# A convolution, attention and spectral kernel: the last attention tiles placed inside the first spectral images, and the score's last step split in two

**Profiler page.** How to read it: one execution, slowest core, us unless ns; L and a number is a source line. 1 busy time by engine, 2 the same in 40 slices (tenths; PEclk the granted TensorE clock), 3 DMA queues, 4 the chain that set the end, 5 groups by cost and what they waited for, 6 DMA issues and landing times.

```text
span 26081.8 us, 438710 instructions
## 1 busy us (share of the span) xinstructions
PE 21378.2 (82%) x168343; PEld 7352.2 (28%) x168474; DVE 21110.4 (81%) x17833; ACT 20805.1 (80%) x20197; POOL 19593.1 (75%) x17886
## 2 busy tenths in 40 slices
PE   7778888888888888888888888888888765699999
PEld 1212222222222222222222222222222211377777
DVE  9999999999999999999999999999999700111111
ACT  8879999999999999999999999999998999400000
POOL 8999999999999999999999999999999600000000
PEclk9999999999999999999999999999999988899999
DMA  0000000000000000000000000000000000100000
GB/s 9 1 2 2 2 4 2 4 2 4 2 4 2 4 2 4 2 4 2 4 2 4 2 4 2 4 2 4 2 3 2 3 1 1 30 6 6 6 6 5
DMA packets 170813, 99.08 MB, mean 4 GB/s; under 512 B 137774, under 2 KB 155950, under 8 KB 168654
## 3 DMA queue, kind: packets, MB, share of 16 engines
q1 hardware_dynamic: 168302, 69.85, 1.2%
q0 software_dynamic: 352, 0.07, 0.0%
HBM read 44.66 MB, written 16.86 MB: 2 GB/s over the span
## 4 chain that ended last, share of the span: by engine, by line
POOL 36%; DVE 28%; PE 15%; issue 12%; ACT 7%; POOLq 0%; DMA 0%; DVEq 0%; ACTq 0%; SPq 0%
POOL arena L537 36%; DVE arena L892 22%; PE xps L1183 9%; ACT arena L659 7%; PE acc L1193 4%; DVE arena L819 4%; PE acc L1018 2%; DVE arena L806 1%; PE acc L1167 0%; DVE xps L864 0%; PE e_ps L1138 0%; DVE arena L818 0%; ACT arena L673 0%; POOLq L531 0%; DVE arena L840 0%
## 5 line engine op out<-in xcount | busy, mean ns | idle before, releaser
L537 POOL TENSOR_SCALAR arena<-arena 128x1024 f32<-128x1024 f32 x17856 | 19578.8, 1172 | 1064.4 <-PE acc L1018 1019.5
L892 DVE SCALAR_TENSOR_TENSOR arena<-xps,arena 128x992 f32<-128x992 f32 (+1 forms) x16000 | 18715.1, 1249 | 208.9 <-POOL arena L537 190.9
L659 ACT ACTIVATE arena<-arena 128x1024 f32 (+1 forms) x16384 | 17175.3, 1139 | 1609.8 <-PE e_ps L1031 1598.9
L1018 PE MATMUL acc<-arena 128*32 128x512 f32 x83456 | 10087.0, 610 | 3398.0 <-DVE arena L892 3392.5
L1031 PE MATMUL e_ps<-arena 128*32 128x512 f32 x65536 | 8083.9, 612 | 856.6 <-ACT arena L659 850.0
L1018 PEld LDWEIGHTS acc<-arena 128*32 128x32 f32 x83456 | 2419.7, 111 | 10629.6 <-DVE arena L892 6282.4
L1031 PEld LDWEIGHTS e_ps<-arena 128*32 128x32 f32 x65536 | 2051.1, 112 | 6331.3 <-issue 4291.2
L673 ACT ACTIVATE arena<-arena 128x1024 f32<-128x1024 f32 x3008 | 3259.3, 1143 | 237.1 <-PE acc L1018 237.0
L729 ACT ACTIVATE arena<-xps 128x512 f32<-128x512 f32 x512 | 306.3, 598 | 3211.2 <-PE xps L1183 3211.2
L956 DVE COPY arena<-xps 128x512 f32<-128x512 f32 x512 | 354.1, 692 | 2907.2 <-PE xps L1183 2907.2
L1183 PE MATMUL xps<-arena 128*128 128x512 f32 (+3 forms) x8192 | 2323.2, 436 | 20.5 <-issue 19.1
(11 more groups left out here) (136 smaller groups left out, 1793.1 us busy)
## 6 DMA issues: line engine op xcount, KB each, us to landing
arena<-in_x SPq DMA_DIRECT2D x32, 512.0 KB, 5.5
arena<-tokens_after_attention SPq DMA_DIRECT2D x17, 512.0 KB, 4.0
arena<-padded_filters SPq DMA_DIRECT2D x32, 256.5 KB, 4.7
arena<-arena SPq DMA_DIRECT2D x16, 512.0 KB, 6.3
tokens_after_attention<-arena SPq DMA_DIRECT2D x16, 512.0 KB, 4.6
out<-arena SPq DMA_DIRECT2D x16, 512.0 KB, 3.7
arena<-in_L_ffn_M_phi_plus SPq DMA_DIRECT2D x16, 256.0 KB, 3.5
arena<-in_L_ffn_M_phi_minus SPq DMA_DIRECT2D x16, 256.0 KB, 4.5
```

What stands on the lines that cost most here:

```text
L537: last = v.tensor_scalar(slot_tile(un, s, q, grp).rearrange("p (h w) -> p h w", h=H), tap_of(src, p.base[q]), BIG, nw[:, c, p.base[q], o:o ...
L659: last = nc.scalar.activation(tring[:, (r % TRING) * GROUPS + j, :], kT[:, bass.ds(at, HW)], ACT.Tanh, bias=qT[:, bass.ds(at + (tile * P + ...
L892: last = v.scalar_tensor_tensor(here(t), there(xbuf(xk)), nw[:, c, tap, o:o + 1], here(t), ALU.max, ALU.add)
L1018: last = mm(acc[ROWS * grp:ROWS * (grp + 1), k * BANK:(k + 1) * BANK], hot, slot_tile(un, s, q, grp)[:, k * BANK:(k + 1) * BANK], start=Fa ...
```

**Starting point.**

| what | us |
|---|---|
| median of three timed runs | 26034.04 |
| the profiled execution, its own time | 26083.62 |
| its span in the trace | 26081.8 |
| TensorE busy / VectorE busy / ScalarE busy / GpSimd busy | 21378.2 / 21110.4 / 20805.1 / 19593.1 |
| GpSimd's tiles (L537): busy, idle before them | 19578.8, 1064.4 (1019.5 of it until TensorE's sums L1018 freed the ring) |
| VectorE's tiles (L892): 16,000, busy | 18715.1, 1249 ns each |
| the score's last step (L819): 128, busy | 1024.9, 8007 ns each |
| ScalarE's tanh (L659): 16,384, busy | 17175.3 |
| TensorE's tanh sums (L1031): 4,096 quads of 16 matmuls, busy | 8083.9 |
| VectorE's reciprocal in the spectral layer norm (L939): 17 | 6544 ns each |

**Task.**

```python
# layer 0, twice (w1, w2), with batch norm, a squeeze-and-excite gate and a residual
out[n, co] = -sum(abs(patches - w[co]))
# layer 1, attention (n = 1024 tokens, d = 128)
q, k = inputs @ Wt, inputs @ Wx
h = tanh(q[:, :, None, :] + k[:, None, :, :] + bh)
e = einsum('bqkd,d->bqk', h, Wa[:, 0]) + ba[0]
e = exp(e - max(e, axis=-1, keepdims=True))
a = (e * mask) / (sum(e * mask, -1) + EPS)      # mask: keys q-1, q, q+1
t = t + a @ inputs
# layer 1, spectral: 16 filters, each causal convolution followed by a 128x128 matrix
out = einsum('btkd,k,kde->bte', U_plus, s, Mpp) + einsum('btkd,k,kde->bte', U_minus, s, Mpm)
```

**Modification.**

- `stage` replaces the loop over the 16 spectral images: images 0 to 3 are unrolled and carry 3, 3, 3 and 2 of the last 11 attention tiles, three (two) tanh quads to each of the 32 steps; image 4 is unrolled without any, and a loop runs the rest. `solo` keeps two tiles, with the folding of the matrices and the first image's layer norm beside them.
- `toep` holds four Toeplitz forms in place of 32; every step of every image loads its own form four steps ahead (256.5 KB each).
- `filter_sums` writes one set of sums in `xps`, in two halves with a semaphore each, where it alternated between two sets; the layer norm's averages and transposes use the other half of `xps` in place of `e_ps`, which the attention now uses. In images that carry attention, VectorE makes both copies of a step and ScalarE none.
- The score's last `tensor_scalar`, which took two pointer operands (`ba` and `m_cur`), becomes two: one on the single column `m_cur`, and one on the three scores with one pointer operand.

```diff
@@ -77,6 +77,9 @@
 TB = HALF // P
 FW = HALF + 1
 NK = 2 * NF
+
+TOEP = 4
+TAIL = 5
...
         tok = take(HW)
         uT = take(2, FW)
         uR = take(2, HALF)
...
         FIN_PE, FIN_DVE, FIN_ACT = 3, 9, 1
         POST_PE, POST_DVE, POST_ACT = 6, 7, 7
         M_STEPS = 6
         LN_PE, LN_DVE, LN_ACT = 3, 6, 2
...
@@ -359,8 +369,29 @@
             n = n_img
             unit("c2", n - 2, 2 * n - 2, 0, first_half(n - 3), {"evict": n - 1, "fin": n - 4, "scored": (n - 3, 2)})
             unit("c2", n - 1, 2 * n - 1, 1, second_half(n - 3), {"post": n - 2, "scored": (n - 3, 6)})
-            solo([(n - 2, t) for t in range(3, TILES)], {"fin": n - 3, "post": n - 1, "scored": (n - 2, 2)})
-            solo([(n - 1, t) for t in range(TILES)], {"fin": n - 2, "scored": (n - 2, 7)})
+            solo([(n - 2, 3), (n - 2, 4)], {"fin": n - 3, "post": n - 1, "scored": (n - 2, 2)})
+
+        def stage(engine, image):
+
+            n = n_img
+            image(0, [(n - 2, 5), (n - 2, 6), (n - 2, 7)], None)
+            image(1, [(n - 1, 0), (n - 1, 1), (n - 1, 2)], n - 2)
+            image(2, [(n - 1, 3), (n - 1, 4), (n - 1, 5)], None)
+            image(3, [(n - 1, 6), (n - 1, 7)], None)
+            image(4, [], n - 1)
+            with engine.Fori(TAIL, n_img) as b:
+                image(b, [], None)
+
+        def quads_at(tiles, n):
+
+            per = len(tiles) * TQUADS // NK
+            mine = [(tiles[r // TQUADS], r % TQUADS) for r in range(n * per, (n + 1) * per)]
+            return mine, [tile for tile, r in mine if r == TQUADS - 1]
+
+        def convolved(engine):
+
+            engine.wait_ge(ring_used, closed(2 * n_img - 1))
+            engine.wait_ge(box_used, 2 * n_img + 1)
 
         def follows(kind, img, un):
...
+                for n in range(NK):
+                    if not (isinstance(b, int) and b == 0 and n < TOEP):
+                        sp.wait_ge(filt_sums[1], b * NK + (n + 1 - TOEP))
...
+            stage(sp, image)
+            store_out(n_img - 1)
             sp.wait_ge(mid_stored, 16 * n_img)
-            sp.wait_ge(x_loaded, 16 * n_img)
-            sp.wait_ge(x2_copied, 16 * n_img)
-            sp.wait_ge(res_loaded, 16 * n_img)
-
...
-                    for sign, name in enumerate(("plus", "minus")):
-                        sp.dma_start(raw[:, k % 2, sign], a["L1_ffn_M_phi_" + name][:, k].rearrange("i d e -> d i e"))\
-                            .then_inc(m_loaded[k % 2], 16)
-                src = bass.AP(tensor=filt, offset=kp * FROW, ap=[[1, P], [1, FW]])
-                sp.dma_start(toep[:, kp, :], src).then_inc(toep_loaded, 16)
-
-            sp.sem_inc(out_stored, 16)
-            sp.dma_start(tok, mid_dram[0]).then_inc(tok_loaded, 16)
-            with sp.Fori(0, n_img) as b:
...
@@ -815,8 +870,9 @@
                 else:
                     last = v.tensor_tensor(prod, windows(k, -1, 3), diagonals(3), ALU.mult)
                 s.link(dve, last)
+                s.link(dve, v.tensor_scalar(m_cur, m_cur, col["ba"], None, ALU.subtract))
                 s.link(dve, v.tensor_reduce(e_cur, prod, AX.X, ALU.add))
-                s.link(dve, v.tensor_scalar(scores3[:, bass.ds(parity(img) * (TILES * 3) + 3 * k, 3)], e_cur, col["ba"], m_cur, ALU.add, ALU.subtract))
+                s.link(dve, v.tensor_scalar(scores3[:, bass.ds(parity(img) * (TILES * 3) + 3 * k, 3)], e_cur, m_cur, None, ALU.subtract))
 
             def boxes(un, xk, src):
...
+            def solo(segs, hooks):
+                first = {"centre": centre, "eps": add_eps, "scale": scale, "blocks": blocks}
+                for s in range(len(segs) * SLOTS_TILE):
+                    ended = ended_tile(s, segs, hooks)
+                    if ended:
+                        score(*ended)
+                    if s == 0:
+                        convolved(dve)
+                        v.memset(uT[:, :, 0:1], 0.0)
+                    for half in (0, 1):
+                        hooked(s, half, hooks, late=7)
+                        at = 2 * s + half
+                        if at < NF:
+                            fold(at)
+                        elif HALF_OF.get(at) in first:
+                            first[HALF_OF[at]](0)
+
+            walk(dve, unit, solo)
+            score(n_img - 2, 4)
+
+            def image(b, tiles, fin):
                 dve.wait_ge(tok_loaded, (b + 1) * 16)
                 v.tensor_copy(residual, tok).then_inc(residual_kept, 1)
                 for n in range(NK):
-                    dve.wait_ge(filt_sums, b * NK + (n + 1))
-                    dve.wait_ge(filt_mixed, b * NK + (n + 1))
-                    v.tensor_copy(conv_out[:, n % 3, 0, :], xps[:, (n % 2) * HW:(n % 2) * HW + HALF]).then_inc(filt_copied_dve, 1)
+                    for par in (0, 1) if tiles else (0,):
+                        dve.wait_ge(filt_sums[par], b * NK + (n + 1))
+                        dve.wait_ge(filt_mixed, b * NK + (n + 1))
+                        v.tensor_copy(conv_out[:, n % 3, par, :], xps[:, par * HALF:(par + 1) * HALF]).then_inc(filt_copied[par], 1)
+                    for img, tile in quads_at(tiles, n)[1]:
+                        score(img, tile)
+                    if fin is not None and 1 <= n <= 4:
+                        finish(fin, n - 1)
                     if n == AT_CENTRE:
                         centre(b + 1)
                     elif n == AT_EPS:
                         add_eps(b + 1)
                     elif n == AT_SCALE:
                         scale(b + 1)
-
+                dve.wait_ge(filt_sums[1], b * NK + NK)
                 blocks(b + 1)
                 dve.wait_ge(residual_kept, b + 1)
                 dve.wait_ge(filt_mixed, b * NK + (NK + MIX_CREDIT))
...
-                    o0 = (n % 2) * HW
-                    if n >= 2:
-                        pe.wait_ge(filt_copied_dve, b * NK + (n - 1))
-                        pe.wait_ge(filt_copied_act, b * NK + (n - 1))
-                    for par in range(2):
-                        src = par ^ odd
-                        lead = 0 if (odd and par == 0) else 1
-                        for i in range(TB):
-                            last = mm(xps[:, o0 + par * HALF + i * P:o0 + (par + 1) * HALF], u[:, src, i, :],
-                                      f[:, lead:lead + HALF - i * P], start=(i == 0), stop=(i == TB - 1), skip_group_check=True)
-                    last.then_inc(filt_sums, 1)
+                def filter_sums(n, par):
+                    odd = n % 2
+                    src = par ^ odd
+                    lead = 0 if (odd and par == 0) else 1
+                    if par == 0:
+                        pe.wait_ge(toep_loaded[n % TOEP], b * (16 * NK // TOEP) + 16 * (n // TOEP + 1))
+                    if not (isinstance(b, int) and b == 0 and n == 0):
+                        pe.wait_ge(filt_copied[par], b * NK + n)
+                    f = toep[:, n % TOEP, :]
+                    for i in range(TB):
+                        last = mm(xps[:, par * HALF + i * P:(par + 1) * HALF], u[:, src, i, :],
+                                  f[:, lead:lead + HALF - i * P], start=(i == 0), stop=(i == TB - 1), skip_group_check=True)
+                    last.then_inc(filt_sums[par], 1)
 
                 def mix(n):
                     k, odd = divmod(n, 2)
-                    pe.wait_ge(filt_copied_dve, b * NK + (n + 1))
-                    pe.wait_ge(filt_copied_act, b * NK + (n + 1))
+                    for par in range(2):
+                        pe.wait_ge(filt_copied[par], b * NK + (n + 1))
                     for par in range(2):
                         for r, (lo, hi) in enumerate(SEGS):
                             last = mm(acc[:, par * HALF + lo:par * HALF + hi], mf[:, k, odd, r, :], conv_out[:, n % 3, par, lo:hi],
                                       start=False, stop=(n == NK - 1), skip_group_check=True)
                     last.then_inc(filt_mixed, 1)
 
+                pe.wait_ge(ln_dve, (b + 1) * LN_DVE)
                 for n in range(NK):
-                    filter_sums(n)
+                    beside = [(img, tile, r) for (img, tile), r in quads_at(tiles, n)[0]]
+                    filter_sums(n, 0)
+                    if beside:
+                        tanh_quad(*beside[0])
+                    filter_sums(n, 1)
+                    if beside:
+                        tanh_quad(*beside[1])
                     if n == 0:
                         pe.wait_ge(residual_kept, b + 1)
+                        if not (isinstance(b, int) and b == 0):
+                            pe.wait_ge(result_ready, b)
                         recent()
                     else:
                         mix(n - 1)
+                    for quad in beside[2:]:
+                        tanh_quad(*quad)
+                    if fin is not None and 2 <= n <= 4:
+                        finish(fin, n - 2)
                     if n == AT_MEAN:
+                        if fin is not None:
```

(122 more changed lines are left out.)

26 lines of the change are left out of this document (4 added, 22 removed).

**Estimate beforehand.** VectorE and GpSimd together bound the convolution stage, ScalarE the solo attention, TensorE the spectral images. 26034 less 870 (tail) and 830 (score) gives 24334, say 24340 us, range 24170 to 25220.

**Effect.** New time over old: 0.9687, so faster.

| | before | after |
|---|---|---|
| median of three runs, us | 26034.04 | 25208.21 (25197.11 to 25230.44) |
| ratio to before, with its 95% interval | | 0.9687 (0.9674 to 0.9701) |
| span of the profiled execution, us | 26081.8 | 25195.3 |
| start of the solo attention to the end, us | 5406 | 4577 |
| the score's last step, mean over all 128, us | 8.0 | 7.5, and 0.21 for the new step in front |

The kernel became 826 us faster, 3.1%. It lies 870 us above the predicted 24340 us, just under the top of the range (25220), and almost at the time of the rival in which only the tail gains (25170).

A forecast was written before the change was run, and what follows sets the result against it.

The forecast's parts named there:

- the rival in which only the tail gains: In the score: any three-element form reading SBUF beside a busy GpSimd waits, not the second pointer; 25170 us, chance 0.25.
- the tail's part of the prediction: From the solo attention to the end: 4530 us where 5402 us stood, 870 us less.
- The overlap of attention and spectral images: In the loaded spectral images: a step with three tanh quads needs 12.5 to 12.9 us on ScalarE or TensorE.
- 268 + 1236 + 340 + 2688 = 4532 us: Tail: two solo tiles at 134 us, three images at 412, one at 340, twelve at 224; given as 4530 us.
- The 340 us of the image with two tiles: In the tail: the time of the one spectral image that carries two attention tiles, 340 us.
- One set of sums and streamed forms: In the plain spectral images: 3 us allowed per image for the single set of sums, which the reciprocal can hold up.
- The split of the score: At the score's last step: if the two new steps don't wait for GpSimd to pause, 830 us are gained.
- the term of 830 us: In the score: gain taken from at most 880 us, because posts still hold VectorE up.
- the bound of 114 x 7.7 = 880 us: In the score: the most to gain, some 114 waits with GpSimd idle 7.7 us at each.

**Why the tail's part of the prediction was right and the score's was wrong.**

**The main cause of the measured 826 us is the tail**: eleven attention tiles moved beside the first spectral images. With the new tail and the old one-step score the kernel took 0.9679 of the time of before, and with both parts of the change 0.9687: the same within the intervals (0.0016 and 0.0013 either way). From the start of the solo attention to the end the trace has 5406 us before and 4577 after, 829 us less.

**The overlap of attention and spectral images: right.** The step was that ScalarE (12.5 us per three quads) and TensorE (12.5 to 12.9 us) carry a loaded step side by side. It took 12.6 us, with TensorE busy for 98.6% of the three loaded images. The clock was granted at 0.83 beside ScalarE's solo attention, where TensorE was busy for 1047 of 1740 us, and at 1.00 once it had the spectral sums to fill its gaps, the lower figure a mean between the levels of 1.2 and 2.4 GHz; a quad of tanh sums took 2.5 us on average in the first (1020 us for 416) and 1.92 us in the second. The terms were predicted as 268 + 1236 + 340 + 2688 = 4532 us and measured as 286 + 1277 + 352 + 2662 = 4577: the loaded images are 426 us and not 412, and the last solo tiles need 18 us more. In a loaded image 32 steps of 12.6 us make 403 us and leave 23 us that come once an image, where 32 steps of 6.5 us leave 13 us in an image without attention; part of the difference is that TensorE idles 6 us in each of the three images and 1.5 us in one of the twelve. The 340 us of the image with two tiles were low by the prediction's own figures, 32 x (6.9 + 2 x 2.0) = 349 us; it measured 352. So the gain was 829 us for a forecast 870.

**One set of sums and streamed forms cost nothing.** The forecast allowed 3 us for each of the twelve spectral images without attention. They take 221.8 us where all took 221.3; the streaming raised the DMA share from 0.02 to 0.15 and delayed no step.

**The split of the score: wrong, and this is the step that failed.** The prediction read an 8.9 us step with two pointer operands beside a 0.14 us step with one element and none, put the wait down to the second pointer, and counted 830 us for its removal. The rows differed in two things, and it was the other. With one pointer the step over three elements still takes 8.5 us beside GpSimd. With two pointers and one element it takes 0.27 us, and the kernel before with only that change runs at 0.9796. So the change removed a property that had no price, and the term of 830 us came to nothing. The last unit does end 58 us earlier in the trace after (20618 against 20676 us), but 37 us of that are GpSimd's own tiles, whose time varies by 50 us between traces, and the ratios of the timed runs show no gain.

The trace of the kernel before could have settled it. The prediction took the gate's last step, 1,024 elements and no pointer, as one that does not wait, by its 1.7 us in the stretch from 5,000 to 19,000 us. All 16 of them show more:

```profile
L852 DVE TENSOR_SCALAR arena<-arena x16: 694/1678/12548, 1482.6 to 20848.4; - x12, 128x1024 f32<-128x1024 f32 x4
```

It takes 0.69 us where GpSimd is silent, 1.7 us at the median, and twice, at 1,483 and 20,057 us, 12.5 and 10.5 us: a step without any pointer that waits as long as the score's.

**What makes it wait.** Six spellings of the subtraction were timed or traced. Three elements from SBUF to SBUF in the plain form wait 8 us, with one pointer or two; two tensor inputs from SBUF wait 8 us; one element at a time does not wait (0.21 to 0.27 us); three elements in the accumulating form do not (0.22 us). In the 14 scores behind the last unit, where GpSimd is silent, the old step takes 0.29 us.

The Trainium skill, in "SBUF — State Buffer", "Who interferes with whom", says that VectorE shares a port pair with GpSimd, that copies and the `tensor_scalar` without an accumulator may take it, and that a second SBUF input is read through it. The traces agree: plain three-element steps 8.5 us, two SBUF inputs 8.5 us, the accumulating form 0.22 us. In "VectorE: DVE Perf Modes", "What auto-detection actually checks", the Trainium skill has a one-source instruction from SBUF to SBUF use both ports if the outermost sizes above one of source and destination are even or equal, which three elements against three are; with a single element, where no size is above one, the step here took 0.21 us. Which ports an instruction takes stands in no trace; only the waits do. On the length of the wait the measurement differs: the Trainium skill's "SBUF — State Buffer", "SBUF: two separate sides", has the loser blocked for the other's whole instruction, but one of GpSimd's tiles lasts 1.1 us, and the score's step waited through up to eleven of them, until the end of GpSimd's run of tiles or one tile ahead of it. How the turn is handed over was not isolated and stays open, for some steps got it within 1.7 us between two tiles.

**Where the rest of the 830 us would have been.** That the wait holds GpSimd up was right, but the bound of 114 x 7.7 = 880 us was mis-sized. It priced every score by one, and it took the wait to vanish once its cause is out of the score. In the trace of the kernel before, 109 scores waited, and the pauses of GpSimd at their ends add up to 694 us, 0.6 to 8.8 us each. And with the score in one-element steps the kernel was only 530 us faster than the full change, with the accumulating form 570 us; GpSimd's idle time fell from 1043 to 564 and 508 us. Part of what is left is the same wait at other addresses. With one-element steps in the score, the 24-element product at the end of an image's attention went from 0.56 to 10.8 us, and the gate's last step over 1024 elements from 1.7 to 9.6 us; against the kernel before they cost VectorE 133 and 104 us more in all, and GpSimd paused for 249 us at the ends of these 28 waits. That they had been cheap because the score's stall left GpSimd short of ring, so that it paused for 0.2 us at each quad around the product, is argued and not shown; around the gate's step there was no such pause, and it was cheap all the same. Putting the gate's step too into the accumulating form brought it to 1.22 us and the kernel from 0.9469 to 0.9434 of before. The product was not changed in any run, so what its 10.8 us cost the kernel is not shown.

**The chances.** The rival, that any three-element form reading SBUF beside a busy GpSimd waits, had 0.25 and 25170 us, and its time is what was measured (25208 us); its rule was too wide, as the accumulating form over three elements does not wait. The rows that were read supported it as well as they supported the second pointer, since none had three elements and one pointer, and the gate's 12.5 us spoke for it.

**What to carry to other kernels.**

- When GpSimd streams without a pause, a plain VectorE `tensor_scalar` over several elements from SBUF to SBUF, or a `tensor_tensor` with two SBUF inputs, can wait for its next pause, not for one instruction. Spell such steps in a form that did not wait here: one element a partition (0.21 us), an input from PSUM (1.20 to 1.22 us for 1024 elements, every time), or the accumulating form, even at half the speed per element (1.22 us instead of 0.69 us for 1024 elements).
- Before a wait is put down to an operand, find or make the row that differs in that operand alone, and look at the longest of the instructions that are said not to wait, over the whole trace. And when one such wait is removed, look for the next instruction of the same kind: a short duration may be due to the stall that is about to go.
- Stages bound by different engines can be laid over each other step by step until both engines are full; here the sum of the terms from rows of the separate stages was right to 1%.

**What the runs showed of the hardware that was not expected.**

- A three-element VectorE instruction waited up to 12.5 us beside GpSimd tiles of 1.1 us that ran back to back, and in turn starved GpSimd's ring: each such wait was followed by a pause of GpSimd, 7.7 us at the median and 0.6 to 8.8 us in all.
- Of 109 such waits of 5.2 to 12.5 us in the kernel before, each ended within one tile of the end of a GpSimd run.
- The same wait hits a `tensor_tensor` with two SBUF inputs (0.50 or 11.03 us for the same instruction, by GpSimd's pauses), and not a `tensor_scalar` that writes an accumulator (0.22 us for 3 elements, 1.22 us for 1024).
- `scalar_tensor_tensor` with one input in PSUM and one in SBUF, VectorE's main work here, ran 16,000 times at 1.25 us beside the same stream without such waits.
